# A two-layer network with a delta rule: u from one product of the inverse, doubled corners, and a rearranged start

### What does this kernel compute?

```python
# layer 0, per token: scores between heads, not between tokens
q, k, v = split(reshape(xn @ Wqkv.T, (b, n, 16, 24)))          # 8 columns each
attn = softmax(einsum('bnhd,bngd->bnhg', q, k) / 8)
out = einsum('bnhg,bngd->bnhd', attn, v) @ Wproj.T + bproj
# layer 1, per head (16 heads, state 64 x 64), token by token
def step(S, xs):
    kt, vt, qt, at, bt = xs
    v_old = einsum('bhij,bhj->bhi', S, kt)
    upd = vt - at[..., None] * v_old
    S = clip(at * S + bt * upd[..., :, None] * kt[..., None, :], -5.0, 5.0)
    return S, einsum('bhij,bhj->bhi', S, qt)
# then y * silu(gate), projected by Wo; beside it top-4 of 16 experts, all computed and weighted
```

### Which lines change?

The change has four parts. (1) In the delta rule, the scaled keys are multiplied with the state first, the result is subtracted from the values, and u is one product of the inverse with that; w, its copy and the weights for it (`neg_gamma`) are gone, and GpSimd scales the key columns in place. (2) `corner` and `lower_b` have two buffers, and their loads are issued earlier in SyncE's order; the loads of `inv_t` and of the blocks move as well. (3) In layer 0 the query, key and value columns are laid out anew and the parts of the scores are taken in another order. (4) The turning and storing of layer 1's weights, and the gates, move from between the layers into layer 0. Beside these, the table of ScalarE is loaded earlier in a step and some buffers share memory.

```diff
-            copy_weights(wqkvT[:], 0, TP[:, 0:3 * D])
+            act.wait_ge(s_tp, 1)
+            by_head = TP[:, 0:3 * D].rearrange("p (h c) -> p h c", c=3 * DH0)
+            for k in range(2):
+                a.activation(wqkvT[:, k * D:(k + 1) * D].rearrange("p (h d) -> p h d", d=DH0),
+                             by_head[:, :, k * DH0:(k + 1) * DH0], ACT.Copy)
+            a.activation(wqkvT[:, 2 * D:3 * D].rearrange("p (d h) -> p h d", d=DH0),
+                         by_head[:, :, 2 * DH0:3 * DH0], ACT.Copy).then_inc(s_tc, 1)
...
-                x_v = qkv[:, g % 2, i, :].rearrange("p (g c) -> p c g", c=3 * DH0)[:, 2 * DH0:3 * DH0, :][:, None, :, :]
+                x_v = qkv[:, g % 2, i, 2 * D:3 * D].rearrange("p (d g) -> p d g", d=DH0)[:, None, :, :]
...
         def sync_layer0(sp):
             load_weights(sp)
+            store_weights(sp)
+            store_gates(sp)
...
+                    if g == 0 and e < 10:
+                        turn_weights(pe, e)
+                    if not l0 and e == 2:
+                        sum_gates(pe)
+                    if not l0 and e == 3:
+                        turn_sums(pe)
+                    if not l0 and e == 8:
+                        turn_gates(pe)
...
-        lower_b = sb1("lower_b", [P, NI, P])
-        corner = sb1("corner", [P, NI, 2 * BL])
+        lower_b = sb1("lower_b", [P, 2, NI, P])
+        corner = sb1("corner", [P, 2, NI, 2 * BL])
...
+            if z.vg_on:
+                sp.wait_ge(s_nt, nth(b1))
+                sp.wait_ge(s_st_low, nth(m, 16))
+                waited(sp)
+                sp.dma_start(lower_b[:, z.sm % 2], lower_rows(z.cm, z.sm)).then_inc(s_ld_lower, 16)
+                if s % 4 != 2:
+                    load_corners(sp, z)
+                    load_inverses(sp, z)
...
-            if z.vg_on:
-                sp.wait_ge(s_inv[1], nth(b1))
-                sp.wait_ge(s_st_low, nth(m, 16))
+                sp.dma_start(dinv_d[1, z.group], blocks_l[:]).then_inc(s_st_xt, 16)
+                sp.wait_ge(s_st_x, 16 * (z.group + 2))
                 waited(sp)
-                sp.dma_start(lower_b[:], lower_rows(z.cm, z.sm)).then_inc(s_ld_lower, 16)
+                load_corners(sp, z)
...
-                g.tensor_tensor(rhs[:, z.sm % 2, :, :, 1, :], k_tok[:, z.sm].rearrange("p (b h) j -> p h b j", h=HP),
-                                col[:, :, :, None].to_broadcast([P, HP, B, DH]), ALU.mult).then_inc(s_gk, 1)
+            if z.solve_on:
+                pool.wait_ge(s_ks, nth(n))
+                pool.wait_ge(s_silk, nth(b1))
+                pool.wait_ge(s_ld_gam[z.sb % 2], (4 * z.cb + z.sb // 2 + 1) * 32)
+                g.tensor_tensor(k_cols[:, z.sb], k_cols[:, z.sb], gamma[:, z.sb % 2], ALU.mult).then_inc(s_gk, 1)
...
+            if z.kq_on:
+                x.preload_act_table_set("silu_and_others")
...
-            if z.solve_on:
-                act.wait_ge(s_wt, nth(b1))
-                x.activation(w_cols[:].rearrange("p b t -> p (b t)"), P7[:, :], ACT.Copy).then_inc(s_wc, 1)
...
-            w_product(z)
             values_turned(z)
+            keys_by_state(z)
...
-                pe.wait_ge(s_wc, nth(n))
-                pe.wait_ge(s_vc, nth(n))
-                pe.wait_ge(s_state, nth(n - 1))
-                for b in range(B):
-                    t_.matmul(P7[:, col(b)], w_cols[:, b, :], state[:, b].rearrange("p h i -> p (h i)"), start=(b == 0), stop=False)
+                pe.wait_ge(s_less, nth(n))
+                pe.wait_ge(s_inve[2], nth(n))
                 for b in range(B):
                     for h in range(HP):
-                        last = t_.matmul(P7[:, col(HP * b + h, DH)], inv_t[:, sl, h * B + b, :], rhs[:, sl, h, b, 0, :],
-                                         start=False, stop=(b == B - 1 and h == HP - 1))
+                        last = t_.matmul(P7[:, col(HP * b + h, DH)], inv_t[:, sl, h * B + b, :], rhs[:, sl, b, h, :],
+                                         start=True, stop=True)
...
-        def w_product(z):
-            pe, t_, n, a, b1, nx = nc.tensor, nc.tensor, z.n, z.a, z.b1, z.sb % 2
+        def keys_by_state(z):
+            pe, t_, n, a, b1 = nc.tensor, nc.tensor, z.n, z.a, z.b1
             if z.solve_on:
                 pe.wait_ge(s_gk, nth(b1))
+                pe.wait_ge(s_state, nth(n))
...
-                pe.wait_ge(s_inve[2], nth(b1))
-                for h, b in PAIRED:
-                    last = t_.matmul(P7[head(h), col(b)], rhs[:, nx, h, b, 1, :], inv_t[:, nx, h * B + b, :],
-                                     start=True, stop=True)
-                last.then_inc(s_wt, 1)
+                for b in range(B):
+                    last = t_.matmul(P7[:, col(b)], k_cols[:, z.sb, b, :], state[:, b].rearrange("p h i -> p (h i)"), start=True, stop=True)
+                last.then_inc(s_ks, 1)
...
+        def values_less_keys(z):
+            dve, v, b1 = nc.vector, nc.vector, z.b1
+            if z.solve_on:
+                dve.wait_ge(s_vc, nth(b1))
+                dve.wait_ge(s_ks, nth(b1))
+                now = rhs[:, z.sb % 2].rearrange("p b h j -> p (b h j)")
+                v.tensor_tensor(now, now, P7[:, :], ALU.subtract).then_inc(s_less, 1)
```

More of the change, by code:

```diff
@@ L391, in scalar_layer0 @@
                 l0, m = g < NG, g - 1
+                if m == 0:
+                    act.wait_ge(s_prep, PREP_W)
                 if m >= 0:
@@ L407, in scalar_layer0 @@
                 for e in range(SUMS):
+                    if g == 0 and e < 10:
+                        copy_turned_weights(act, e)
+                    if not l0 and e == 4:
+                        exp_sums(act)
                     for name in ACT_PIECES.get(e, ()):
@@ L697, in vector_layer0 @@
                 if l0:
-                    scores(g, 0)
+                    if g == 0:
+                        score_products(g, 0)
+                    score_sums(0)
+                    score_products(g, 1)
+                    score_sums(1)
                 if m >= 0:
@@ L701, in vector_layer0 @@
                 if l0:
-                    scores(g, 1)
+                    score_products(g, 2)
+                    score_sums(2)
+                if not l0:
+                    floor_gates(dve)
                 if m >= 0:
                     router_combine(m)
+                if not l0:
+                    finish_gates(dve)
                 if l0:
-                    scores(g, 2)
-                    scores(g, 3)
+                    score_products(g, 3)
+                    score_sums(3)
                     link(v.tensor_reduce(smax[:], rows, AX_X, ALU.max))
@@ L776, in build_program @@
         exp_bias = sb1("exp_bias", [P, NT, H1])
-        neg_gamma = sb1("neg_gamma", [P, NT, H1])
         w_kq = sb1("w_kq", [P, 2, P])
+        conv_kq = sb1("conv_kq", [P, 16])
+        decay = sb1("decay", [P, 2, NI, P])
+        lower = sb1("lower", [P, NI, P])
+        lower_b = sb1("lower_b", [P, 2, NI, P])
+        state = sb1("state", [P, B, HP, DH])
+        worst = sb1("worst", [P, 1])
         w_vg = sb1("w_vg", [P, 2, P])
         w_o = sb1("w_o", [P, P])
-        conv_kq = sb1("conv_kq", [P, 16])
         conv_vg = sb1("conv_vg", [P, 16])
@@ L943, in build_program @@
         s_umax = sem("u_max_of_groups")
-        s_halo = [sem(f"halo_zeroed{j}") for j in range(3)]
+        s_halo = sem("halo_zeroed")
         s_ck = sem("k_taps")
@@ L1043, in sync_deltanet, with store_gates @@
             sp.dma_start(g_d[H1:H1 + HP].rearrange("h n t -> (h n) t"), zeros[0:HP * NT, 0:P]).then_inc(s_prep, 16)
-            sp.wait_ge(s_prep_a, 4)
+            sp.wait_ge(s_wtc, 10)
+            for k in range(4):
+                sp.dma_start(w_d[k, 0:NC].rearrange("c d p -> d c p"), w_stage[:, k]).then_inc(s_prep, 16)
+            sp.dma_start(wo_d[1:NC + 1].rearrange("c p d -> p c d"), wo_stage).then_inc(s_prep, 16)
+        def store_gates(sp):
+            sp.wait_ge(s_prep_a, 4)
+            n8 = P // H1
+            for j in range(n8):
+                for dst, src in ((g_d[0:H1], g_turned), (gamma_d, gamma_turned)):
+                    sp.dma_start(dst.rearrange("h (m n) t -> n h m t", n=n8)[j], src[j * H1:(j + 1) * H1]).then_inc(s_prep, 16)
+            sp.wait_ge(s_prep_v, 7)
             n4 = P // (2 * H1)
@@ L1049, in sync_deltanet @@
                     sp.dma_start(ab_d[HP:HP + H1, kind].rearrange("h (m n) t -> n h m t", n=n4)[j], rows).then_inc(s_prep, 16)
[L1050 to L1060, removed]
             sp.wait_ge(s_prep, PREP)
[L1062 to L1066, removed]
+        PREP_W = 16 * (7 + NS + 1 + 4 + 5)
+        PREP = PREP_W + 16 * (8 + 16)
         def load_kq_weights(sp, c):
@@ L1138, in sync_step @@
                 sp.wait_ge(s_st_low, nth(a - 1, 16))
-                sp.wait_ge(s_st_x, 32 * (z.next_group + 1))
+                sp.wait_ge(s_st_x, 16 * (z.next_group + 1))
+                sp.wait_ge(s_st_xt, 16 * (z.next_group + 1))
                 waited(sp)
```

(114 more changed lines are left out.)

202 lines of the change are left out of this document (79 added, 123 removed).

### What does the profiler show before the change?

The page is one execution under the profiler, slowest core; times in us unless marked ns, Lnnn a source line. Parts: engine busy times, 40 slices in busy tenths (PEclk is TensorE's granted clock), DMA queues, the critical chain, the costliest instruction groups (busy, mean ns, idle before and its releaser), DMA issues.

```text
span 2730.1 us, 56904 instructions
## 1 busy us (share of the span) xinstructions
PE 2070.8 (76%) x19734; PEld 1665.5 (61%) x19734; DVE 1840.7 (67%) x2822; ACT 1524.6 (56%) x3059; POOL 1067.1 (39%) x1408
## 2 busy tenths in 40 slices
PE   3387777777779445788888888888878888888786
PEld 1255555555556333677777777767667677767675
DVE  6897897897891144666767667667757667667432
ACT  2166466466465445666676566566566566566320
POOL 0033433433442205345445535535535534525510
PEclk9799899899898755798999788889888888888876
DMA  3000000000000344667676666666766776676543
GB/s 106 0 1 1 1 1 1 1 1 1 1 1 1 88 121 112 156 173 173 167 185 171 156 163 164 158 166 170 155 164 167 157 168 167 151 166 159 129 109 98
DMA packets 663850, 288.68 MB, mean 106 GB/s; under 512 B 220528, under 2 KB 648512, under 8 KB 663488
## 3 DMA queue, kind: packets, MB, share of 16 engines
q1 hardware_dynamic: 663488, 284.33, 42.6%
HBM read 141.66 MB, written 142.65 MB: 104 GB/s over the span
## 4 chain that ended last, share of the span: by engine, by line
PE 29%; DVE 26%; issue 13%; POOL 11%; ACT 8%; DMA 7%; SPq 6%; POOLq 1%; DVEq 0%; ACTq 0%
DVE prod L643 6%; DMA corner<-dinv_d 5%; POOL blocks_x L1246 5%; POOL block_prod L1244 4%; PE psum L1578 3%; PE psum L1528 3%; DVE attn L645 3%; PE psum L499 3%; SPq L1115 2%; PE psum L480 2%; PE psum L1575 2%; PE psum L471 2%; PE psum L1705 1%; PE psum L1604 1%; PE psum L1601 1%
## 5 line engine op out<-in xcount | busy, mean ns | idle before, releaser
L280 POOL TENSOR_TENSOR moe_sum<-moe_sum,weighted 128x512 f32<-128x512 f32 x128 | 263.5, 2058 | 486.4 <-ACT weighted L355 484.1
L499 PEld LDWEIGHTS psum<-w_all,hidden 128*128 128x128 f32 x2048 | 251.3, 194 | 76.1 <-issue 75.4
L480 PE MATMUL psum<-xn2T,w_all 128*128 128x512 f32 x512 | 264.1, 630 | 37.4 <-ACT hidden L339 37.4
L1246 POOL TENSOR_TENSOR blocks_x<-blocks_x,block_prod 128x30 f32<-128x30 f32 (+14 forms) x480 | 248.4, 518 | 44.6 <-issue 5.5
L499 PE MATMUL psum<-w_all,hidden 128*128 128x128 f32 x2048 | 252.5, 277 | 15.4 <-ACT hidden L339 15.4
L1244 POOL TENSOR_TENSOR block_prod<-blocks_l,blocks_x 128x30 f32<-128x30 f32 (+14 forms) x480 | 225.3, 469 | 36.4
L1264 POOL TENSOR_TENSOR rhs<-k_tok,neg_gamma 128x512 f32<-128x512 f32 x64 | 67.7, 1057 | 424.6 <-PE psum L1578 424.2
L339 ACT ACTIVATE hidden<-psum,b_t 128x512 f32<-128x512 f32 x256 | 172.9, 690 | 65.8 <-PE psum L480 64.9
L355 ACT ACTIVATE weighted<-psum,combine 128x128 f32<-128x128 f32 x480 | 136.5, 368 | 102.9 <-PE psum L499 102.9
L1474 ACT ACTIVATE decay<-decay,bias_s 128x128 f32<-128x128 f32 x512 | 156.5, 388 | 36.3 <-DVE bias_s L1920 36.3
L1528 PE MATMUL psum<-xn2T,w_kq 128*128 128x262 f32 x448 | 148.9, 489 | 33.9 <-DVE pmat L1963 33.9
(11 more groups left out here) (261 smaller groups left out, 5122.6 us busy)
## 6 DMA issues: line engine op xcount, KB each, us to landing
decay<-g_d SPq DMA_DIRECT2D x65, 512.0 KB, 9.6
lower_d<-lower SPq DMA_DIRECT2D x64, 512.0 KB, 4.0
lower_b<-lower_d SPq DMA_DIRECT2D x64, 512.0 KB, 7.2
y_in<-y_d SPq DMA_DIRECT2D x65, 256.0 KB, 3.6
q_cols_d<-q_cols SPq DMA_DIRECT2D x64, 256.0 KB, 2.6
k_rows_d<-k_tok SPq DMA_DIRECT2D x64, 256.0 KB, 3.3
gamma<-gamma_d SPq DMA_DIRECT2D x128, 128.0 KB, 6.4
v_gate_d<-gate SPq DMA_DIRECT2D x64, 256.0 KB, 2.5
```

Source lines behind the costliest of these rows:

```text
L280: g_.tensor_tensor(moe_sum[:], moe_sum[:], weighted[:, n % 2], ALU.add).then_inc(s_acc, 1)
L480: t_.matmul(H1_BANKS[u % 3][:, :], w1_all[:, e, k * P:(k + 1) * P], xn2T[:, m * GTOK:(m + 1) * GTOK], start=True, stop=True).then_inc(s_h1, 1)
L499: last = t_.matmul(bank[:, i * P:(i + 1) * P], hidden[:, e % 3, k, i * P:(i + 1) * P], w2_all[:, e * HT + k, :], start=(k == 0), stop=(k = ...
L1246: then(g.tensor_tensor(blocks_x[:, j + 1:BL, 0:j], blocks_x[:, j + 1:BL, 0:j], prod, ALU.subtract))
```

### What were the times without the change?

| | |
|---|---|
| time, median of 3 runs | 2717.61 us (2715.39 to 2721.03) |
| profiled execution, its own time / span | 2731.69 / 2730.1 us |
| mean granted TensorE clock | 0.852 |
| busy share PE / DVE / ACT / POOL | 76% / 67% / 56% / 39% |

### What did the forecast say?

It took VectorE to hold layer 0, a chain of gates and stores between the layers, and TensorE's work and waits in the delta rule. 80 + 55 + 185 = 320 us saved gave 2400 us, between 2310 and 2490.

### What happened to the run time?

Faster: a run takes 6.0% less time than it did.

| | before | after |
|---|---|---|
| time, median of 4 runs | 2719.32 us (2715.39 to 2722.94) | 2555.24 us (2550.17 to 2559.43) |
| ratio, 95% interval | | 0.9396 (0.937 to 0.9422) |
| profiled execution, own time / span | 2731.69 / 2730.1 us | 2559.43 / 2557.8 us |
| busy share PE / DVE / ACT / POOL | 76 / 67 / 56 / 39% | 75 / 71 / 58 / 39% |
| last expert sum begins on the chain | 907.04 us | 794.50 us |

The kernel is 164 us faster by the medians. The last three rows say where: all of it is won before the delta rule begins, and the delta rule itself takes as long as before.

A forecast was written before the change was run, and what follows sets the result against it.

The forecast's parts named there:

- Layer 0: First stage: the value product falls from 5449 ns to 3 us, 96 us in all, counted as 80 us because of TensorE.
- Between the layers: From last expert sum (907 us) to first projection (968 us): gate mathematics and stores move into layer 0, saving about 55 us.
- The delta rule: Stage of 25.6 us steps: the w product and two waits go, a subtraction comes back; 185 us saved.
- I take 2.9 us a step over 64 steps: Delta rule: net saving per step from removed product and waits, less some 0.8 us for subtraction and hop; 185 us.
- The wait for the corners should go with the second buffer: Delta rule: TensorE's wait for the corners, 71.1 us with its issue or 1.65 us a step, should disappear.
- The strongest way to the other side: Slower case: state, keys, subtraction, u path stretches delta-rule steps from 25.6 to 29 us, giving 2800 us; slower chance 0.03.
- the inversion as a limit: Delta rule: GpSimd's inversion of blocks, already on the chain, limits what the step can gain; no size given.

### Why the forecast of 2400 us was wrong

The forecast had three terms: 80 us from layer 0, 55 us between the layers, 185 us in the delta rule, 320 us in all, so 2400 us within 2310 to 2490 us. Measured were 2719.3 us before and 2555.2 us after, a gain of 164 us: the right side, half the size.

Layer 0: right in its mechanism, too small. VectorE's value product, which read the values with a stride of 24 elements, fell from 5449 to 2402 ns, and 32 of them give 97 us; the score product rose from 2371 to 2619 ns, which takes 8 us back and which the forecast did not have. It cut its 96 us to 80 us because TensorE would become the next limit. By the chain, the last expert sum begins about 113 us earlier (907.04 to 794.50 us). The chain there now runs mostly through TensorE, which packed more, busy 349 of 400 us instead of 293; VectorE is as full as it (356 of 400 us). The parts of the scores were also put in another order, and how the 113 us divide was not tried. The Trainium skill says in "SBUF — State Buffer", section "Door 1: The DMA port swizzle", that consecutive accesses within one 16-byte line get full bandwidth, so that float32 can be strided for free only up to four elements; the trace agrees, with 5449 ns at a stride of 24 and 2402 ns at unit stride; no other stride was run.

Between the layers: right. From the last expert sum to the first projection there were 61 us; now the projection starts while those sums still run.

The delta rule: wrong, and this is more than the whole miss, since the two stages ahead of it gave 174 us by the trace where 135 us were forecast. From the first projection to the end the kernel took 1762.3 us before and 1763.6 us after, where 185 us less had been forecast. The failing step was "I take 2.9 us a step over 64 steps". It added up TensorE's product that goes (1.2 us), its mean wait for the corners (1.65 us) and a wait before the turned keys with a table load in it (0.9 us), less some 0.8 us for the new subtraction, as if everything taken from TensorE shortened the step. TensorE did lose work, 917.7 to 810.0 us busy from 1300 to 2400 us, but it waits that much longer. The forecast priced what the change removes and did not price the new order of loads, which the change names and the diff shows in part: at the head of a step SyncE now issues the 512 KB decay load, in every fourth step the last quarter of the blocks, then 512 KB of `lower_b` and the corners one behind the other.

The main cause of the lost gain, shown by a run, is the load of the last quarter of the 32x32 blocks, moved from the end of every fourth step to behind the next decay load. This load is 128 KB and landed in 2.8 us before and in 9.2 us after. ScalarE, which now turns the blocks early in its fixed order, waited 101.4 us for it in 1100 us, with the three other engines behind it, and the step where it waits took 33 to 42 us. With this one load put back the kernel took 2482.2 us, 73 us less. ScalarE's earlier place was left as it is in every run, so what it adds alone is not known. The Trainium skill says in "DMA: Bandwidth & Descriptors", section "Queues, rings and completion order", that on each DMA engine the descriptors of a queue are consumed in ring order; the trace agrees, in that the small load issued 0.8 us behind the 512 KB one landed after 8.9 us.

The earlier loads of `lower_b`, the corners and the inverse cost too: with them put behind the gamma loads instead, the kernel took 2529.3 us, 26 us less. With these and the block load both moved it took 2462.1 us, and its 64 steps 1484 us from the first to the last, against 1575 us in the changed kernel and 1574 us before. So the order of loads ate some 90 us, about half of what was forecast for this stage; the other half, 2.9 against 1.4 us a step, was there in no order tried. With the old order for all of these loads and everything else new the kernel took 2500.3 us and its 64 steps 1521 us: there the new u with all that goes with it is worth 53 us, 0.8 us a step.

"The wait for the corners should go with the second buffer": it did not. It was 71.1 us in 43 steps and is 73.6 us in 42. Before, it came at every second step; after, once in four, in the step where the corners wait for the store of freshly inverted blocks, which now lands in 11.8 us and not 4.8.

The strongest way to the other side, a longer path from the state through GpSimd's scaled keys and the subtraction to u, did not occur: in 1100 us TensorE waits 6.3 us for the subtraction and none at the product of the scaled keys with the state. With the subtraction left out the kernel took 2544.8 us, 10 us less, which the intervals do not tell from nothing.

What stays open is what holds the other half, with both loads moved and the steps still between 19 and 32 us. The latency of the inverted blocks' trip through DRAM is a small part at most: with SyncE's waits for their stores taken out ahead of the corner and inverse loads, and the block load put back and reading rows stored earlier, the kernel still took 2449.4 us, 33 us less than with the block load put back alone. GpSimd's inversion and the sheer load of the one queue remain, and no run told them apart. The forecast named the inversion as a limit and gave it no price; with both loads moved it makes up 27.4% of the chain that ended last from 1400 to 2160 us, against 15.6% in the kernel before, which speaks for it and does not show it.

### What carries over to other kernels?

A wait taken from the busiest engine is worth what the whole step gets shorter, so look at the rhythm of the steps and not at a mean: a mean of 25 us was mostly 20 and 31 in turn, and became steps such as 34, 20, 20 and 27. When a change moves loads within one in-order queue, price each small load by what is issued just before it; a prefetch that is not urgent does harm in front of a load that is. And an early place in one engine's fixed order is only good if what it waits for is early too.

### What did the runs show of the hardware?

The issue of a transfer is not a fixed price. On SyncE's queue a corner pair took 1.74 us to issue at one place in the kernel before, and 6.26 us at one in the changed kernel, right behind two 512 KB loads:

```profile
1651.94 1.74 SPq L1115 DMA_DIRECT2D corner<-dinv_d  x2
```

```profile
1690.82 0.55 SPq L1132 DMA_DIRECT2D lower_b<-lower_d  x1
1691.56 6.26 SPq L1221 DMA_DIRECT2D corner<-dinv_d  x2
1698.09 3.65 SPq L1230 DMA_DIRECT2D inv_t<-dinv_d  x4
```

These are single places: over 30 pairs from 1400 to 2160 us it was 1.2 to 5.8 us before, 2.8 us on average, and 1.2 to 7.5 us after, 4.7 us on average. Adding up all issue rows of these 760 us, the queue spent about 440 us issuing before and about 550 after, for the same transfers per step. SyncE issues in the order of its program, so a long issue delays all that stands behind it: in the second view the loads of `inv_t` begin only at 1698.09 us.

A small load right behind a large one on the same queue can land as late as the large one. At 1767 us the 512 KB decay load and the 128 KB block load issued 0.8 us behind it both landed 8.9 us after their issue; at the end of a step, where the kernel before had it, the block load landed in 2.8 us.
